# The self term of a graph layer as an identity added on VectorE to the diagonal adjacency tiles

## What was changed

The four identity matmuls, the copy to `tmp` and the tile `tmp` go. Instead VectorE adds the identity to the four 128 x 128 blocks on the diagonal of tile g of group g, in the ring, before that tile is used. It does so at k = g - 1 (k = 0 for g = 0), ahead of the tail steps and the low part that are due there, and waits for the arrival of tile g first. TensorE and ScalarE wait for the add before they read tile g.

```diff
-        tmp = sb("tmp", [P, B, D])
...
-        self_ready = sem("self_ready")
+        self_added = sem("self_added")
...
                     tile_arrived(pe, p, g, k)
+                    if p == L2 and k == g:
+                        pe.wait_ge(self_added, g + 1)
                     for q in range(B - SPLIT[p]):
                         nc.tensor.matmul(acc[:, :], nat_b[:, k * B + q, :], ring[:, k % SLOTS, q, :], start=opens and q == 0, stop=False)
                     tail(2 * k + 1)
-                    if p == L2 and k == 2:
-
-                        pe.wait_ge(self_ready, g + 1)
-                        for b in range(B):
-                            nc.tensor.matmul(acc[:, b * P:(b + 1) * P], tmp[:, b, :], ident[:, :], start=False, stop=False)
...
                     tile_arrived(act, p, g, k)
+                    if p == L2 and k == g:
+                        act.wait_ge(self_added, g + 1)
...
-                    if p == L2 and k == 0:
-                        nc.scalar.activation(tmp[:, :, :], grp(nat_b, g), ACT.Copy).then_inc(self_ready, 1)
...
                 for k in range(TILES):
+                    if p == L2 and k == max(g - 1, 0):
+
+                        tile_arrived(dve, p, g, g)
+                        for b in range(B):
+                            eye = ring[:, g % SLOTS, b, b * P:(b + 1) * P]
+                            last = nc.vector.tensor_tensor(eye, eye, ident[:, :], ALU.add)
+                        last.then_inc(self_added, 1)
                     tail(k)
                     dve.wait_ge(split_hi, ((AGG[p] - 1) * GROUPS + g) * TILES + k + 1)
```

## The program it belongs to

```python
def _L2_gnn_ref(x, adj, weight):
    n = adj.shape[0]
    adj_hat = adj + jnp.eye(n, dtype=adj.dtype)
    deg = jnp.sum(adj_hat, axis=1)
    d_inv_sqrt = (deg + 1e-08) ** (-0.5)
    support = d_inv_sqrt[:, None] * adj_hat * d_inv_sqrt[None, :]
    out = jnp.matmul(jnp.matmul(support, x), weight)
    return jax.nn.relu(out)

h = jnp.maximum(_layernorm(x, axis=-1), 0.0)
x = x + _L0_gnn_ref(h, adj, ...)   # message passing with a GRU cell
h = jnp.maximum(_layernorm(x, axis=-1), 0.0)
x = x + _L1_gnn_ref(h, adj, ...)   # attention; uses adj.T
h = jnp.maximum(_layernorm(x, axis=-1), 0.0)
x = x + _L2_gnn_ref(h, adj, L2_gnn_weight)
h = jnp.maximum(_layernorm(x, axis=-1), 0.0)
x = x + _L3_gnn_ref(h, adj, L3_gnn_W)   # hyperbolic, aggregates over the same adj
return x
```

## Baseline

| | |
|---|---|
| median of 3 runs | 1245.48 us (1240.59 to 1245.63) |
| profiled execution, its own time | 1241.97 us |
| span of the profile | 1240.2 us |
| TensorE matmul busy | 1179.3 us (95%) |
| VectorE busy | 875.8 us (71%) |
| ScalarE busy | 774.9 us (62%) |
| GpSimd busy | 459.9 us (37%) |
| layer three, from its first product to its last, about | 725 to 935 us |
| TensorE busy in 785.00 to 813.00 us, one group of layer three | 28.00 of 28.00 us, granted clock 1.00 |
| VectorE busy in the same stretch | 19.60 of 28.00 us |

### One profiled run, no edit

One profiled execution on the slowest core, in us unless ns is written; L12 is line 12 of the kernel. 1 busy time (PEld: TensorE's weight loads), 2 busy tenths in 40 slices (PEclk: granted clock), 3 DMA queues, 4 the chain that ended last, 5 costly groups with the idle time before them and its releaser, 6 DMA issues.

```text
span 1240.2 us, 19203 instructions
## 1 busy us (share of the span) xinstructions
PE 1179.3 (95%) x5452; PEld 712.7 (57%) x5452; DVE 875.8 (71%) x1686; ACT 774.9 (62%) x1668; POOL 459.9 (37%) x397
## 2 busy tenths in 40 slices
PE   5999999999999899999999999999998899999995
PEld 4777777777777333333333346666665556565653
DVE  5665656656656899888899845667766677777774
ACT  5866676667666655766656344556655667676763
POOL 4644445434445456555656731222222200000000
PEclk9999999999999999999999999999999899999998
DMA  9999999999999667667676658888888577777771
GB/s 323 316 355 340 347 335 351 345 353 347 339 352 339 225 201 241 223 210 237 210 229 216 224 203 305 294 306 304 305 293 290 177 248 261 261 254 265 258 268 51
DMA packets 115557, 341.06 MB, mean 275 GB/s; under 512 B 7728, under 2 KB 17200, under 8 KB 99120
## 3 DMA queue, kind: packets, MB, share of 16 engines
q1 hardware_dynamic: 108672, 337.67, 79.1%
q10 hardware_dynamic: 6832, 2.76, 0.8%
HBM read 271.19 MB, written 69.21 MB: 274 GB/s over the span
## 4 chain that ended last, share of the span: by engine, by line
PE 39%; issue 22%; ACT 1%; POOL 1%; DVE 1%; POOLq 1%; DMA 0%; DVEq 0%; ACTq 0%
PE acc_ps L482 17%; PE t_ps L435 8%; PE t_ps L490 5%; PE t_ps L459 2%; PE t_ps L460 2%; PE t_ps L464 2%; PE e L322 1%; PE t_ps L441 1%; PE e L383 1%; POOLq L1161 0%; ACT split_hi_t L706 0%; PE e L390 0%; DMA ring<-kept 0%; POOL sc L1194 0%; ACT junk L623 0%
## 5 line engine op out<-in xcount | busy, mean ns | idle before, releaser
L1041 DVE TENSOR_TENSOR split_lo_t<-ring,split_hi_t 128x1024 fp32r<-128x1024 f32 (+1 forms) x128 | 229.6, 1796 | 122.5 <-PE t_ps L464 95.0
L1092 DVE TENSOR_TENSOR t_lo<-t_ps,t_hi 128x512 fp32r<-128x512 f32 x256 | 171.9, 687 | 144.3 <-ACT t_hi L778 144.0
L706 ACT ACTIVATE split_hi_t<-ring 128x1024 fp32r<-128x1024 f32 (+1 forms) x128 | 190.1, 1486 | 126.7 <-DMA ring<-kept 126.4
L482 PE MATMUL acc_ps<-att_p,nat_a 128*128 128x512 f32 x512 | 239.2, 605 | 2.7 <-POOL att_p L1250 1.6
L1217 POOL TENSOR_TENSOR t_out<-t_hi,t_lo 128x512 f32<-128x512 f32 x128 | 166.8, 1305 | 198.3 <-DVE t_lo L1092 190.7
L1250 POOL TENSOR_TENSOR att_p<-att_w,ring 128x512 f32<-128x512 f32 x128 | 163.1, 1290 | 120.7 <-PE acc_ps L482 54.5
L482 PEld LDWEIGHTS acc_ps<-att_p,nat_a 128*128 128x128 f32 x512 | 91.2, 189 | 143.4 <-issue 111.1
L778 ACT ACTIVATE t_hi<-t_ps 128x512 fp32r<-128x512 f32 x256 | 149.1, 601 | 36.2 <-PE t_ps L519 33.7
L1083 DVE SCALAR_TENSOR_TENSOR att_w<-t_ps,exp_ms,ring 128x512 f32<-128x512 f32 x252 | 171.7, 739 | 0.0
L519 PE MATMUL t_ps<-ident,ring 128*128 128x128 f32 x1024 | 156.9, 278 | 7.8 <-DMA ring<-in_adj_dram 7.8
L519 PEld LDWEIGHTS t_ps<-ident,ring 128*128 128x128 f32 x1024 | 130.8, 144 | 43.7 <-issue 8.8
(11 more groups left out here) (175 smaller groups left out, 1704.7 us busy)
## 6 DMA issues: line engine op xcount, KB each, us to landing
ring<-in_adj_dram SPq DMA_DIRECT2D x128, 1024.0 KB, 6.2
ring<-kept SPq DMA_DIRECT2D x128, 1024.0 KB, 4.8
kept<-t_out SPq DMA_DIRECT2D x128, 512.0 KB, 8.0
x_all<-in_x_dram SPq DMA_DIRECT2D x8, 256.0 KB, 8.8
out_dram<-x_new ACTq DMA_DIRECT2D x8, 256.0 KB, 5.3
w_nat<-in_L_gnn_W_ih_dram ACTq DMA_DIRECT2D x1, 192.0 KB, 4.5
w_nat<-in_L_gnn_W_hh_dram ACTq DMA_DIRECT2D x1, 192.0 KB, 6.3
w_nat<-in_L_gnn_W_msg_dram ACTq DMA_DIRECT2D x1, 64.0 KB, 2.7
```

Source lines behind the costliest of these rows:

```text
L482: nc.tensor.matmul(acc_ps[:, :], nat_a[:, jb, :], att_p[:, jb % PBUFS, :], start=jb == 0, stop=jb == BLOCKS - 1).then_inc(att_mm, 1)
L706: nc.scalar.activation(split_hi_t[:, k % 4, 0:SPLIT[p], :], ring[:, k % SLOTS, B - SPLIT[p]:B, :], ACT.Copy).then_inc(split_hi, 1)
L1041: nc.vector.tensor_tensor(split_lo_slot(p, k), ring[:, k % SLOTS, B - SPLIT[p]:B, :], split_hi_t[:, k % 4, 0:SPLIT[p], :].bitcast(F32), AL ...
L1092: nc.vector.tensor_tensor(t_lo[:, jb % LAG, :], t_ps[jb % LAG][:, :], t_hi[:, jb % LAG, :].bitcast(F32), ALU.subtract).then_inc(lo_ready, 1)
```

## Expected

TensorE was taken as the bound, busy 28.00 of 28.00 us in a group of layer three. Groups two to five +9.6 us, the other four -3.2, gave +6.4 us, about 1251.5 us, range 1243 to 1258.

## On the chip

Slower: a run takes 0.93% more time than it did.

| | before | after |
|---|---|---|
| median, 7 runs each | 1243.59 us | 1255.78 us |
| lowest to highest | 1240.31 to 1245.63 us | 1249.84 to 1257.32 us |
| ratio to before | | 1.0093, 95% interval 1.0073 to 1.0114 |
| one profiled execution each, span | 1240.2 us | 1253.9 us |

The account below looks back on a forecast made before the run.

Parts of the forecast that it names:

- The removed matmuls: TensorE, layer three: identity matmuls cost 0.88 us a group, 7.0 us in all eight; 0.5 us counted in group zero.
- The adds: VectorE, layer three: the four adds are an estimated 1.0 us a group, which VectorE has.
- The stalls: VectorE waits for tile g, delaying tail steps TensorE needs: groups two to five +1.9, +1.8, +2.7, +3.2 us, matmul saving included.
- Group one, forecast as harmless: Layer three, group one: nothing due near the add is urgent, so it should give the full 0.9 us.
- the sum: Layer three: +9.6 us for groups two to five, -3.2 for the other four, +6.4 us; the rest only shifts.
- The opposite way: Layer three: earlier tiles or more tail slack hide the waits, 7 us return, about 1239 us; faster by over 0.5%: 0.13.

## Review

### Why the prediction had the direction right and the size too small

**The main cause.** The change made the kernel slower by 12.2 us (ratio 1.0093) since it put a wait into VectorE's in-order program ahead of urgent work. At k = g - 1 VectorE stood 2.4 to 3.5 us until tile g had arrived, then added for 0.9 us, and the tail steps of the earlier groups came late. TensorE, which had no slack, stood still for VectorE once in each of groups two to five, 12.8 us in all, and lost another 7.2 us at a lower clock behind three of these stalls; the matmuls that went gave back 6.9. Three further kernels show that the wait is the cause; the kernel before took 1241.19 us beside them. With the wait kept and the adds left out the kernel took 1246.97 us; with the adds alone in the same place, on a tile that needs no wait, 1233.71; with wait and adds both moved behind the low part of tile g - 1, 1236.05. The adds are cheap only without the wait: behind it the stalls are 12.8 us in place of 8.9, though about 1 us of that difference is one slow operation in group three (below). The Trainium skill's "PSUM — Partial Sum Buffer", section "Engine vs sequencer instructions", says that VectorE's queue is strictly first in, first out. The trace agrees: in group five ScalarE's input for the tail step `third` was ready at 877.80, yet VectorE idled 3.26 us for tile five, added, and began the step at 886.26.

**The removed matmuls: right.** Forecast were 0.88 us in each of seven groups and 0.5 in group zero. With the self term left out altogether each group took 27.04 us instead of 27.93, and group zero, there and in the changed kernel, 0.7 us less. In the two groups after the stalls, six and seven, the change gave that 0.9 us back, as forecast.

**The adds: right.** The estimate, given without its working, was 1.0 us a group; four took 0.90 us. The row of a single one has a median of 284 ns. The Trainium skill's "VectorE: DVE Perf Modes", section "The TRN2 errata — SBUF-src ops pay a fixed extra latency per instruction", has (N + 151) / 0.96 ns for a float32 add of two tensors, checked there at N of 512 and 2048; worked out from it, N = 128 gives an estimated 291 ns. The trace is within 3% of that.

**The stalls: right in the sum, and that was the step that gave the direction.** They were worked out from the arrivals of tiles, the adds and the tail steps: in groups two to five the forecast of +1.9, +1.8, +2.7 and +3.2 us, plus 0.88 of matmuls in each, means 2.8, 2.7, 3.6 and 4.1 us of stall, 13.1 in all. Measured were 3.09, 3.33, 3.07 and 3.33, 12.8 in all. The sum was good to 3%, single groups only to 0.8 us, and part of the agreement is luck. In group three the last operation of `norm` took 1.40 us in place of 0.43, which made that stall about 1 us longer; why, no run shows. In group five the stall was 0.8 us shorter than forecast, as VectorE's waiting, adding and tail steps all went a little faster than the sum had them. Group one, forecast as harmless, was: VectorE waited 3.43 us for the tile there too, with nothing urgent behind it.

**What failed: the sum stopped at the stalls.** It said +6.4 us, with TensorE back at its pace at once. In layer three the two traces differ by 14.67 us from group one on and -0.70 in group zero, and 8.1 us of it is neither recorded stall nor saving; 7.2 of that lie where the clock had fallen. After three of the four stalls TensorE's granted clock fell, with means of 0.53 to 0.58 in the stretch behind, and four float32 matmuls took 3.62 us in place of 1.88. From the transposes of group five to the next tail product it took 6.23 us instead of 3.54. That term was left out. Its sign could have been seen in the kernel before: at the turn from layer three to four the transposes stood idle 4.41 us, and the granted clock of the 7 us behind was 0.57:

```profile
961.94 1.09 PE L322 MATMUL e<-ident,h_new 128*128 128x128 f32 x4 [4.41 <-DVE h_new L816]
```

```profile
961.90:969.00 7.10, 7.06 (x24) 4.25 (x25) 3.21 (x8) 5.88 (x12) 1.24 (x2) 0.57 0.00 0
```

The measured 1255.78 us lies inside the range of 1243 to 1258, but near its upper end for this reason. The forecast time of 1251.5 us hides part of the miss: it started from a median of three runs, 1245.48 us (with +6.4 that is 1251.9, not 1251.5), while seven runs gave 1243.59. The change itself was forecast at +6.4 and measured at +12.2.

**The opposite way, that all waits stay hidden and 7 us come back (about 1239 us), did not come true** in this kernel. Tile five was there 8.91 us after its group's weight product, and 9.04 us before the change: no earlier to speak of. With the adds behind the low part of tile g - 1 the gain does come, short of about 1 us (5.0 of 6.2 us between the weight products, and 1236.05 us for the whole). Left open is why the clock stayed at 1.00 behind one stall of 3.07 us and fell behind one of 3.09; no kernel was built to tell that apart.

### What to carry to other kernels

An operation moved to an engine with idle time brings its wait along, and in an in-order engine everything behind that wait is late too: place it behind the last urgent step before its result is needed, not at the earliest point where it could be made. Here the same adds behind the tail steps and the low part of the same tile were worth 17 us (from 12.2 slower to 5.1 faster). When a stall of a saturated TensorE is priced, look in the profile for what the granted clock did behind other stalls, and add a range for it. Here it was 0 to 2.9 us behind each stall of 3.1 to 3.3 us, and 12.8 us of stalls cost 20.9 in all.

### What the runs showed of the hardware

- The length of a stall alone doesn't say whether the clock falls. In the changed kernel the granted clock went down behind stalls of 3.09 and 3.33 (twice) us and stayed at 1.00 behind 3.07; with the wait alone it went down behind 2.35 and 2.62 us and stayed at 1.00 behind 1.36 and 2.54. These are one profiled execution each.
- Where it fell in the changed kernel, that cost 1.6 us (group three, 5.13 us from the transposes to the next tail product instead of 3.54), 2.7 us (group five) and 2.9 us (group two): from half of the stall to nearly all of it.
- The loss differs even where the stall and the work behind it are the same. At the turn to layer four TensorE stands idle 4.33 to 4.41 us in all six traces, and the 24 matmul records behind take 5.76 us at a mean granted clock of 0.76 with the self term left out, 6.00 us at 0.72 in the changed kernel and 7.19 us at 0.58 in the kernel before. From the views by windows, the kernel before first, then the one without the self term:

```profile
961.94:969.13 7.19, 7.19 (x24) 4.31 (x25) 3.17 (x8) 5.88 (x12) 1.35 (x3) 0.58 0.00 0
```

```profile
954.29:960.05 5.76, 5.76 (x24) 3.25 (x25) 3.18 (x8) 4.63 (x11) 1.25 (x2) 0.76 0.01 3
```

- Four independent adds of 128 x 128 in a row took 0.90 us, so about 205 ns from start to start, against 284 ns for the row of a single one.
